# Another order for the opening of a fused cross-attention and expert kernel: the query block third, the keys relayed in pieces, the value products among the first maxima

**Profiler page.** One profiled execution on the slowest core, in us unless ns is written; L12 is line 12 of the kernel. 1 busy time (PEld: TensorE's weight loads), 2 busy tenths in 40 slices (PEclk: granted clock), 3 DMA queues, 4 the chain that ended last, 5 costly groups with the idle time before them and its releaser, 6 DMA issues.

```text
span 878.2 us, 11757 instructions
## 1 busy us (share of the span) xinstructions
PE 787.3 (90%) x4286; PEld 286.6 (33%) x4286; DVE 626.0 (71%) x1230; ACT 517.2 (59%) x1019; POOL 91.1 (10%) x91
## 2 busy tenths in 40 slices
PE   6687899999999999999999999999999999865940
PEld 4433223232233422232334232333343222444520
DVE  3478888888886588888856788888567878256410
ACT  3534577777775487777655777776566779330200
POOL 0034600000000000000000000000000000522761
PEclk8889699999999999999999999999999999997985
DMA  7798301010010020110100200101020340590235
GB/s 199 155 272 168 91 1 26 1 25 5 22 27 1 2 73 3 26 26 1 27 1 12 62 24 5 26 1 27 1 49 26 99 142 11 180 319 19 40 34 102
DMA packets 46405, 51.14 MB, mean 58 GB/s; under 512 B 8094, under 2 KB 43535, under 8 KB 45568
## 3 DMA queue, kind: packets, MB, share of 16 engines
q1 hardware_dynamic: 43516, 45.14, 19.7%
q0 software_dynamic: 2832, 5.25, 3.3%
HBM read 33.67 MB, written 16.24 MB: 57 GB/s over the span
## 4 chain that ended last, share of the span: by engine, by line
PE 76%; DVE 7%; DMA 6%; ACT 6%; issue 2%; SPq 1%; POOL 0%; POOLq 0%; ACTq 0%; DVEq 0%
PE ps_v L1209 23%; PE ps_s L1232 21%; PE ps_a L1153 17%; ACT region L777 3%; PE ps_m L1189 3%; PE ps_m L1183 3%; DVE cmax L881 2%; PE ps_s L1328 2%; DMA out<-x_in,token_slot 2%; PE ps_s L1116 2%; DMA q_scr<-cand_space 1%; PE ps_a L1157 1%; DMA bqk<-in_bqk 1%; PE ps_m L1179 1%; DVE xn L834 1%
## 5 line engine op out<-in xcount | busy, mean ns | idle before, releaser
L881 DVE TENSOR_REDUCE cmax<-ps_a 128x1 f32<-128x512 f32 x768 | 484.2, 682 | 114.0 <-PE ps_a L1153 113.5
L777 ACT ACTIVATE region<-ps_s 128x512 f32<-128x512 f32 (+1 forms) x807 | 420.4, 608 | 146.2 <-PE ps_s L1232 145.9
L1232 PE MATMUL ps_s<-region 99*128 99x512 bf16 (+1 forms) x807 | 306.2, 385 | 6.1 <-ACT region L777 5.0
L1153 PE MATMUL ps_a<-region 96*128 96x512 bf16 x768 | 294.6, 387 | 17.2 <-DMA region<-q_scr 9.9
L1209 PE MATMUL ps_v<-region 128*17 128x512 f32 (+1 forms) x1664 | 219.6, 600 | 0.7 <-ACT region L777 0.6
L1232 PEld LDWEIGHTS ps_s<-region 99*128 99x128 bf16 (+1 forms) x807 | 79.5, 99 | 228.5 <-ACT region L777 160.8
L1153 PEld LDWEIGHTS ps_a<-region 96*128 96x128 bf16 x768 | 76.0, 99 | 110.5 <-DVE cmax L881 49.3
L615 POOL DMA_INDIRECT token_slot<-cand_id_scr,place_slot x8 | 8.4, 1048 | 645.6 <-DVE place_slot L1032 643.4
L1209 PEld LDWEIGHTS ps_v<-region 128*17 128x17 f32 (+1 forms) x1664 | 27.6, 95 | 72.5 <-ACT region L777 66.3
L1104 PE MATMUL ps_s<-zeros 128*128 128x256 f32 x88 | 25.0, 446 | 14.5 <-DVE finalists L1021 13.3
L741 ACT ACTIVATE xn_t<-ps_m,b_sb 128x512 f32<-128x512 f32 x13 | 8.9, 687 | 37.0 <-PE ps_m L1183 37.0
(11 more groups left out here) (157 smaller groups left out, 465.5 us busy)
## 6 DMA issues: line engine op xcount, KB each, us to landing
region<-in_ew SPq DMA_DIRECT2D x10, 1024.0 KB, 11.5
region<-q_scr SPq DMA_DIRECT2D x16, 192.0 KB, 3.3
region<-k_scr SPq DMA_DIRECT2D x4, 600.4 KB, 7.5
x_in<-in_x SPq DMA_DIRECT2D x4, 512.0 KB, 9.8
region<-q_scr SPq DMA_DIRECT2D x16, 128.0 KB, 3.0
odd_sum<-zeros SPq DMA_DIRECT2D x1, 2048.0 KB, 10.6
att_raw<-pv_raw SPq DMA_DIRECT2D x64, 32.0 KB, 2.0
out<-x SPq DMA_DIRECT2D x4, 512.0 KB, 3.6
```

The costliest lines, as they stand in the source:

```text
L777: act.activation(probs[0:keys, (s.g * KT + kt) % 2, h, :], score_bank(s, j)[0:keys, :], ACT.Exp, scale=SCALE).then_inc(exp_done, 1)
L881: dve.reduce_max(into[:, h, t, c:c + 1], bank, AX.X).then_inc(a_free, 1)
L1153: last = pe.matmul(bank, q_rows[s.g][0:PARTS, h, cols], k_rows[s.g][0:PARTS, h, c * 512:(c + 1) * 512], start=True, stop=True)
L1232: pe.matmul(score_bank(s, j)[0:keys, :], k_rows[s.g][0:PARTS + 3, h, kt * 128:kt * 128 + keys], q_rows[s.g][0:PARTS + 3, h, :], start=True ...
```

**Timings so far.**

| | before |
|---|---|
| median of 3 runs (lowest to highest) | 878.4 us (877.64 to 879.27) |
| profiled execution: time / span | 880.04 us / 878.2 us |
| TensorE busy | 787.3 us, 90% |
| VectorE busy | 626.0 us, 71% |
| ScalarE busy | 517.2 us, 59% |
| GpSimd busy | 91.1 us, 10% |
| mean granted TensorE clock | 0.952 |

**Task.**

```python
q = (layernorm(x) @ Wq + bq).reshape(B, N, 16, 16)
k = (ctx @ Wk + bk).reshape(B, 1601, 16, 16)
v = (ctx @ Wv + bv).reshape(B, 1601, 16, 16)
attn = softmax(einsum('bnhd,bmhd->bhnm', q, k) / 4, axis=-1)
out = einsum('bhnm,bmhd->bnhd', attn, v).reshape(B, N, 256)
x = x + tanh(g_xattn) * (relu(out @ W1 + b1) @ W2 + b2)
y = layernorm(x)
probs = softmax(y @ Wg + bg, axis=tokens)
vals, idx = top_k(probs per expert, 64)
h = three dense layers of the expert on y[idx], times vals
x = x + tanh(g_ffn) * scatter_add(h at idx)
```

**Change tried.** The q projection of block 0 becomes the third projection, and its store and reload are issued ahead of most key work. The keys of head group 0 are relayed in four pieces, each after its own store, in place of one relay per part row after all four. The context is loaded in four column chunks with a semaphore each; the weights of k and q, the biases, the first x block, the identity and the gates are issued from ScalarE's queue; the x blocks 1 to 3 are loaded after the first key relays. The value products move from the stretch before the maxima into it, and so does the key projection `("k", 1, chunk 0)`. The inverse standard deviations of x are computed on GpSimd (`pow` with -0.5) instead of ScalarE's `Sqrt` and VectorE's `reciprocal`; the normalisation of x blocks 1 to 3 goes from VectorE to GpSimd, and their moments are taken between maxima (after 4, 12 and 20 of them). The gates' `Tanh` is computed at the end of the prologue. Declarations and a memset of -0.5 are left out below.

```diff
@@ -63,10 +63,15 @@
-PROJ = ([("k", 0, c, n) for c, n in CHUNKS] + [("k", 1, *CHUNKS[0]), ("q", 0, 0, QB)]
-        + [("k", 1, c, n) for c, n in CHUNKS[1:]] + [("q", 1, 0, QB)] + [("q", m, b * QB, QB) for b in range(1, NB) for m in (0, 1)])
+PROJ = ([("k", 0, *CHUNKS[0]), ("k", 0, *CHUNKS[1]), ("q", 0, 0, QB), ("k", 0, *CHUNKS[2]), ("k", 0, *CHUNKS[3])]
+        + [("k", 1, c, n) for c, n in CHUNKS] + [("q", 1, 0, QB)]
+        + [("q", m, b * QB, QB) for b in range(1, NB) for m in (0, 1)])
 NPROJ = len(PROJ)
-ON_GPSIMD = [4] + list(range(6, NPROJ))
+FIRST_Q, KEYS0 = 2, [0, 1, 3, 4]
+ON_GPSIMD = [3] + list(range(5, NPROJ))
+GPSIMD_ORDER = [("split", c) for c in (3, 5, 6, 7)] + [("normal", 1), ("split", 8), ("split", 9), ("normal", 2),
+                ("split", 10), ("split", 11), ("normal", 3)] + [("split", c) for c in range(12, NPROJ)]
+MOMENTS_AT = {4: 1, 12: 2, 20: 3}
 ON_VECTOR = [c for c in range(NPROJ) if c not in ON_GPSIMD]
@@ -400,23 +408,15 @@
         def _(sp):
-            for k in range(2):
-                sp.dma_start(ctx_sb[0:CH, k, :], ctx_t[k * CH:(k + 1) * CH, :]).then_inc(ctx_in, 16)
-                if k == 0:
-                    sp.dma_start(wk_sb[:, :, :], wk.rearrange("(k p) o -> p k o", k=2)).then_inc(ctx_in, 16)
+            for c, (c0, n) in enumerate(CHUNKS):
+                sp.dma_start(ctx_sb[0:CH, :, c0:c0 + n],
+                             ctx_t[:, c0:c0 + n].rearrange("(k p) s -> p k s", k=2)).then_inc(ctx_in[c], 16)
...
-            load_x(0)
-            sp.dma_start(ident[:, :], const["ident"]).then_inc(ident_in, 16)
-            sp.dma_start(gate_in[:, :], gates).then_inc(gates_in, 16)
-            sp.dma_start(bqk[:, :, :], b_qk).then_inc(ctx_in, 16)
-            sp.dma_start(wq_sb[:, :, :], wq.rearrange("(k p) o -> p k o", k=2)).then_inc(q_in, 16)
-            for b in range(1, NB):
-                load_x(b)
             sp.dma_start(wv_sb[0:CH, :, :], wv.rearrange("(k p) o -> p k o", k=2)).then_inc(v_in, 16)
@@ -459,6 +459,15 @@
+            def relay_first_keys(c):
+
+                c0, n = CHUNKS[c]
+                sp.wait_ge(stored[KEYS0[c]], 16)
+                for row, parts in ((0, 3), (3, 2), (5, 1)):
+                    src = k_scr[0][3 - parts:3, :, c0:c0 + n].rearrange("j (d h) n -> (j d) h n", h=HM)
+                    sp.dma_start(k_rows[0][row * DH:(row + parts) * DH, :, c0:c0 + n],
+                                 src[:, 0:HG, :]).then_inc(k_relaid[0], 16)
+
             def load_q(s):
@@ -508,16 +517,23 @@
-            for c in range(4):
-                store(c)
-            relay_k(0)
-            store(5)
-            load_ones()
-            sp.wait_ge(stored[5], 16)
+            store(0)
+            store(1)
+            relay_first_keys(0)
+            store(FIRST_Q)
+            relay_first_keys(1)
+            store(3)
+            sp.wait_ge(stored[FIRST_Q], 16)
             load_q(Step(0))
             store(4)
+            relay_first_keys(2)
+            relay_first_keys(3)
+            for b in range(1, NB):
+                load_x(b)
+            load_ones()
             relay_k(1)
             load_q(Step(1))
+            store(5)
             load_mlp()
@@ -525,7 +541,7 @@
                 store(c)
-                if c == 9:
+                if c == 8:
                     relay_k(2)
@@ -592,8 +608,8 @@
         def _(pool):
-            for i, c in enumerate(ON_GPSIMD):
-                n = PROJ[c][3]
+            def split(c):
+                n, i = PROJ[c][3], ON_GPSIMD.index(c)
                 full, rest, _ = SPLIT[c % SPLIT_BUFS]
@@ -601,6 +617,31 @@
                                    op=ALU.subtract).then_inc(split_g, 1)
+
+            def inverse_std(b):
+                tiles = slice(b * QT, (b + 1) * QT)
+                pool.wait_ge(ln_mean, QT * (b + 1))
+                pool.tensor_scalar(std[:, tiles], moments[:, tiles, 1], EPS, None, ALU.add).then_inc(var_ready, 1)
+                pool.wait_ge(var_ready, b + 1)
+                pool.tensor_tensor(out=rstd[:, tiles], in0=std[:, tiles], in1=minus_half[:, :],
+                                   op=ALU.pow).then_inc(ln_rstd, 1)
+
+            def x_normal(b):
+                inverse_std(b)
+                pool.wait_ge(ln_rstd, b + 1)
+                pool.wait_ge(xt_filled, 2 * b)
+                for t in range(QT):
+                    tile = b * QT + t
+                    pool.tensor_scalar(xn2[:, t, :], x_in[:, tile, :], moments[:, tile, 0:1], rstd[:, tile:tile + 1],
+                                       ALU.subtract, ALU.mult).then_inc(ln_out, 1)
+
+            pool.wait_ge(half_ready, 1)
+            inverse_std(0)
+            for what, i in GPSIMD_ORDER:
+                if what == "split":
+                    split(i)
+                else:
+                    x_normal(i)
@@ -657,12 +698,13 @@
         def _(act):
+            act.dma_start(wk_sb[:, :, :], wk.rearrange("(k p) o -> p k o", k=2)).then_inc(wk_in, 16)
+            act.dma_start(x_in[:, 0:QT, :], x[0:QB, :].rearrange("(t p) d -> p t d", p=128)).then_inc(x_loaded[0], 16)
+            act.dma_start(bqk[:, :, :], b_qk).then_inc(wk_in, 16)
+            act.dma_start(ident[:, :], const["ident"]).then_inc(ident_in, 16)
+            act.dma_start(wq_sb[:, :, :], wq.rearrange("(k p) o -> p k o", k=2)).then_inc(q_in, 16)
+            act.dma_start(gate_in[:, :], gates).then_inc(gates_in, 16)
             act.wait_ge(eps_ready, 1)
-
-            def block_std(b):
-                act.wait_ge(ln_mean, QT * (b + 1))
-                tiles = slice(b * QT, (b + 1) * QT)
-                act.activation(std[:, tiles], moments[:, tiles, 1], ACT.Sqrt, bias=eps[:, :]).then_inc(ln_std, 1)
@@ -702,25 +744,18 @@
-            act.wait_ge(gates_in, 16)
-            act.activation(gate[:, :], gate_in[:, :], ACT.Tanh).then_inc(gates_ready, 1)
-            act.wait_ge(ctx_in, 64)
+            act.wait_ge(wk_in, 32)
             waiting = []
...
                     projected(i)
-                    if i == 0:
-                        block_std(0)
                     if i in ON_GPSIMD:
...
                     values(i)
-                    if i == KT - 4:
-                        for b in range(1, NB):
-                            block_std(b)
                 for c in ready:
@@ -729,6 +764,8 @@
+            act.wait_ge(gates_in, 16)
+            act.activation(gate[:, :], gate_in[:, :], ACT.Tanh).then_inc(gates_ready, 1)
             act.wait_ge(mlp_in, 16 * LATE_LOADS)
@@ -826,9 +864,10 @@
             def normalise(src, blocks_before, t0=0, tiles=range(QT)):
+                if 0 in tiles and blocks_before >= NB:
+                    wait(dve, ln_std, blocks_before - NB + 1)
+                    dve.reciprocal(rstd[:, t0:t0 + QT], std[:, t0:t0 + QT]).then_inc(ln_rstd, 1)
                 if 0 in tiles:
-                    wait(dve, ln_std, blocks_before + 1)
-                    dve.reciprocal(rstd[:, t0:t0 + QT], std[:, t0:t0 + QT]).then_inc(ln_rstd, 1)
                     wait(dve, ln_rstd, blocks_before + 1)
@@ -850,24 +889,15 @@
-            def x_normal(b):
-                if b:
-                    dve.wait_ge(xt_filled, 2 * b)
-                dve.wait_ge(ln_mean, QT * (b + 1))
-                normalise(x_in[:, b * QT:(b + 1) * QT, :], b, QT * b)
-
             dve.memset(carrier[:, 1:2], 0.0).then_inc(x2_free, 1)
...
             x_moments(0)
-            split(0)
-            x_normal(0)
-            for c in ON_VECTOR[1:5]:
+            normalise(x_in[:, 0:QT, :], 0)
+            for c in ON_VECTOR:
                 split(c)
-            for b in range(1, NB):
-                x_moments(b)
@@ -990,17 +1020,16 @@
-            for what, i, *_ in PROLOGUE_DVE:
-                if what == "xt":
-                    x_normal(i)
-                else:
-                    q, h, c = i
-                    row_max(Step(q // QT), q % QT, h, c)
-                    if i == (QT - 1, HG, 0):
-                        neg_max(Step(0))
-                    if i == (QT, 1, 0):
-                        for j in range(4):
-                            neg_to_parts(Step(0), j)
+            for at, (_, i) in enumerate(u for u in PROLOGUE if u[0] == "max"):
+                if at in MOMENTS_AT:
+                    x_moments(MOMENTS_AT[at])
+                q, h, c = i
+                row_max(Step(q // QT), q % QT, h, c)
+                if i == (QT - 1, HG, 0):
+                    neg_max(Step(0))
+                if i == (QT, 1, 0):
+                    for j in range(4):
+                        neg_to_parts(Step(0), j)
             dve.wait_ge(mlp_in, 16 * LATE_LOADS)
@@ -1110,6 +1139,8 @@
                 rows = CH if kind == "k" else 128
+                if k == 0 and kind == "k":
+                    pe.wait_ge(ctx_in[[at for at, _ in CHUNKS].index(c0)], 16)
                 if k == 0 and kind == "q":
@@ -1120,6 +1151,8 @@
                 pe.wait_ge(ln_out, QT * (b + 1))
+                if b == 0:
```

(31 more changed lines are left out.)

**Forecast.** TensorE was taken to bound the steady steps, untouched by the change, and a chain of transfers the first maxima. Terms -12 + 6.3 + 1 = -4.7 gave 873.7 us, range 867.5 to 879.

**Outcome.**

| | before | after |
|---|---|---|
| median of 6 runs (lowest to highest) | 878.02 us (877.2 to 879.27) | 888.83 us (885.62 to 889.79) |
| profiled execution: time / span | 880.04 / 878.2 us | 889.11 / 887.1 us |
| first maximum starts | 46.49 us | 38.34 us |
| first scores of step 0 start | 98.3 us | 108.4 us |
| VectorE / GpSimd busy | 626.0 / 91.1 us | 620.6 / 112.7 us |

What follows compares the result with a forecast made beforehand.

Steps and rivals of the forecast that it cites:

- may cost 1 us of TensorE stalls: Among the maxima: normalising on GpSimd, each block behind splits and previous transposes, may stall TensorE for 1 us.
- The adverse case: Prologue: late GpSimd blocks stall maxima some 3 us each, key pieces land near 38 us; about 881 us; slower: chance 0.12.
- -12 for the earlier start: Before the maxima: q rows back near 29 us, last key piece near 34.5, so maxima start about 12 us earlier.
- 6.3 for the longer stretch of maxima: From 46.50 to 92.20 us: value products and one key projection add 13 us of TensorE work; at least 52, 6.3 longer.
- The q store: Before the maxima: stored ahead of the keys' relays, it avoids the crowd; 9.78 us before, 3.35 for an uncrowded one.
- The last key piece: Before the maxima: a 3.32 us store, then a relay about as long plus issue; last to land, near 34.5 us.
- no gain: VectorE among the maxima: sheds three normalisations (about 5.5 us), takes three blocks' moments (about as much).

**Why the prediction was wrong.**

**The main cause.** The normalisation of x blocks 1 to 3 was moved from VectorE to GpSimd, where four operations of 128 x 256 take 4.84 us (1.218 us each, against 0.407 on an undisturbed VectorE; in their place among the maxima four took 1.73 to 2.08 us in the kernel before). They stand in one queue with the splits of the projections, which ScalarE waits for before it copies the next transposes out, so GpSimd's work per block (12.28 us from one normalisation to the next) set the pace of the last third of the prologue. TensorE stood at the transposes for 4.3 and 1.8 us, and the maxima behind them stood too. In the first stop its granted clock fell from 1.00 to 0.50 (1.2 GHz). From 78 to 86 us it then worked 6.59 us at 0.50; at full clock that would be about half, so by this estimate the clock cost another 3.3 us. With the normalisations put back on VectorE (the inverse standard deviations stayed on GpSimd, two of them earlier in its queue) the kernel took 877.63 us in place of 888.83, the same as the kernel before (ratio 1.0003, 95% interval 0.9991 to 1.0016). With a quarter of the columns normalised, and every wait kept, it took 883.30; with the normalisations placed earlier in GpSimd's queue, 888.90. So it is the length of the operations on that engine, and not the one place in its queue that was tried otherwise. That GpSimd held up VectorE's maxima instead does not fit: one took 0.68 us at the median in both kernels.

**The step that failed: that normalising on GpSimd "may cost 1 us of TensorE stalls".** It cost 11.1 us: against runs of the kernel before beside it, the kernel was 10.8 us slower with them there and 0.3 faster with them back on VectorE. The prediction named what each block stands behind, the splits and the previous transposes, but did not add up GpSimd's queue. The numbers were in the trace before: GpSimd was already busy 18.5 of the 45.7 us of the maxima, in pieces that alternate with ScalarE. No row had a GpSimd operation of this kind, but a split's first subtraction of 128 x 401 took 0.95 us there against 0.58 on VectorE. At that ratio the four normalisations, 1.4 to 2.1 us on VectorE, come to 2.3 to 3.4 us, and even that sum, with two splits between two blocks, was not made. The ratio turned out to be 3, not 1.6. The adverse case that the prediction named, late GpSimd blocks that stall the in-order transposes and key pieces that land only near 38 us, is the one that came. It was priced at 881 us and was worse.

**The rest of the sum was short too.** The forecast added -12 for the earlier start, 6.3 for the longer stretch of maxima and 1 for GpSimd. The maxima started 8.15 us earlier, and the stretch from the first of them to the first scores grew by 18.3 us, from 51.8 to 70.1. With the normalisations back on VectorE it was 60.8: so 9.3 us of the growth go with them, and 9.0 stay, not 6.3. In that kernel -12 + 6.3 promised a gain of 5.7 us; it gained nothing (-0.3 us).

**"The maxima start about 12 us earlier": 8.15 us.** The q store came down as forecast, from 9.78 to 2.98 us. The last key piece became the last to land, as forecast, but its store took 5.28 us in place of 3.32 (4.7 to 4.9 in three more kernels with the same opening): one queue issues it right behind the reload of q and the relay of an earlier piece. That their traffic is what stretched it is likely and was not tried. The first maximum started at 38.34 us, not 34.5; in the three other kernels it started at 36.6 to 37.2, so the forecast was at least 2 us too early in these as well.

**"At least 52, 6.3 longer" for the value products and one key projection: right as a lower bound, short as a term.** The forecast let the added work fill all of TensorE's idle time in the stretch. It did not: TensorE was idle for 9.2 of the 51.8 us before and for 8.3 of the 60.8 us with the normalisations back on VectorE. With the value products alone put back ahead of the maxima, the changed kernel took 881.81 us, 6.9 us less against the kernel before; with the normalisations on VectorE as well, the same move gave 4.2 us (877.63 to 873.46). Ahead of the maxima they show no cost: TensorE was idle there from 25.0 to 36.5 us, and the first maximum started at 38.41 us with them and at 38.34 without. Moving them was therefore a loss by itself; with the normalisations on VectorE, the earlier start paid for it and no more.

**VectorE: "no gain".** The count was about right (busy 45.68 us from the first maximum to the first scores before, 46.92 after), but a balance of work on one engine says nothing when the work goes to a slower engine in the same chain. In the changed kernel VectorE was busy 12.88 of the 27.30 us from 66.9 to 94.2; with the normalisations back on it, 23.20.

**What the rest of the change is worth.** With both moves undone (normalisations back on VectorE, value products back ahead of the maxima), the early q block, the key pieces, the loads' order and the moments among the maxima remain, and the kernel took 873.46 us, 4.4 us under the kernel before (ratio 0.9945, 0.9928 to 0.9963). Its maxima start 8.9 us earlier; its stretch of maxima is 4.2 us longer. Which of the remaining parts makes it longer stays open. Up to 1.2 us of the gain may be timing and not the change: two small VectorE operations between the last maximum and the first scores took 1.70 us in the kernel before and 0.49 in this one (next but one section). Open too is why the normalisations on GpSimd alone, put into the kernel before, cost only 3.3 us (881.17 us): GpSimd's queue was 1.27 us shorter per block there, because the inverse standard deviations stayed on ScalarE and VectorE; that stretch held less TensorE work; and the value products and the normalisations do not simply add (6.9 and 11.1 us each undone alone, 15.2 together).

**What to carry to other kernels.**

Before work is moved to an engine that looks idle, add up that engine's queue for one period of the loop, with the hand-offs in it, and compare it with the period of whoever waits in order behind it. An engine at 40% can become the pace of a chain when each of its pieces is needed by the next. And when the wait before a stretch gets shorter, leave in it the work that it used to hide, as long as that work still fits. Nor does work added to a stretch go into its idle time by itself: here nearly all of TensorE's idle time stayed.

**What the runs showed of the hardware that was not expected.**

GpSimd's `tensor_scalar` with two per-partition operands took 1.218 us for 128 x 256 and 0.579 us for 128 x 64, in fp32: 0.639 us more for 192 columns more. On a straight line through these two sizes, an estimate, that is 3.3 ns a column and about 0.37 us that do not depend on the columns. VectorE's 0.407 us for 256 columns is a third of it. The Trainium skill (GPSIMD Engine Reference, 4.1 Engine selection) puts elementwise work of one input on GpSimd at roughly line rate and that of two inputs at about twice VectorE's time; here the operation has one tensor input and takes three times VectorE's, and the measurement decides. `pow` on 128 x 4 elements took 1.04 us.

VectorE stretched beside GpSimd. The timeline of the changed kernel, then that of the kernel with the normalisations back on VectorE and the value products back ahead of the maxima (start, duration, engine, line, what; in brackets the idle time before and what ended it), and the same two VectorE operations in the chain of the kernel before:

```profile
102.12 1.15 POOL L618 TENSOR_TENSOR split_own<-split_own 128x512 bf16<-128x512 f32 x1 [1.64 <-ACT split_own L732]
102.21 1.13 DVE L937 CAST neg_parts<-neg_rest 16x128 bf16<-16x128 f32 x1
103.23 1.15 POOL L615 TENSOR_TENSOR split_own<-split_own 128x512 f32<-128x512 f32 x1
103.38 1.14 DVE L940 TENSOR_TENSOR neg_parts<-neg_rest,neg_parts 16x128 bf16<-16x128 f32 x1
```
```profile
89.23 0.21 DVE L931 CAST neg_parts<-neg_rest 16x128 bf16<-16x128 f32 x1
89.48 0.28 DVE L934 TENSOR_TENSOR neg_parts<-neg_rest,neg_parts 16x128 bf16<-16x128 f32 x1
89.56 1.21 POOL L618 TENSOR_TENSOR split_own<-split_own 128x512 bf16<-128x512 f32 x1 [3.33 <-ACT split_own L726]
```
```profile
92.69 0.55 DVE neg_parts L907
93.26 1.15 DVE neg_parts L910
```

The same two small operations take 1.13 and 1.14 us when a GpSimd split has begun before them, and end 0.07 and 0.14 us after it (103.34 and 104.52 us against 103.27 and 104.38); begun ahead of the split they take 0.21 and 0.28. That is 1.8 us between these two kernels on the way from the last maximum to the first scores. In the kernel before they took 0.55 and 1.15 and ended 0.07 and 0.14 us after its splits as well (at 93.22 and 94.40 us; the splits at 93.15 and 94.26), so against it the changed kernel lost 0.6 us by this. The Trainium skill (SBUF — State Buffer, Who interferes with whom) says that VectorE and GpSimd share a port pair that whoever issues first keeps for the whole instruction; the ends in these rows agree.
